# Perceiver layer on one core: finishing the first k chunk tile by tile

## The edit

In piece 3 of the first k chunk alone, TensorE computes tile 2's high and low products and then tile 3's, each tile with a signal of its own. ScalarE copies each tile when it is complete, VectorE adds each tile's other half in an instruction of its own, and the scores of tile 2 and of tile 3 wait for their own tile. All other pieces and chunks stay as they were.

```diff
@@ semaphores @@
+        k0_tile_done, k0_tile_part, k0_tile_stored = sem("k0_tile_done"), sem("k0_tile_part"), sem("k0_tile_stored")
@@ ScalarE @@
                 split_next(w, 2)
-                store_part(which, 0, w, 1)
-                split_next(w, 3)
+                if not which:
+                    store_part(which, 0, w, 1)
+                    split_next(w, 3)
+
+            for t, (done, count), part in ((2, (k0_tile_done, 1), k0_tile_part), (3, (w_used, 3 * PIECES), qk_part)):
+                act.wait_ge(done, count)
+                act.activation(kT[:, t, :], ps[:, SET_B + t - 2, 0:COLS // 2], ACT.Identity,
+                               bias=qk_bias[:, KT + t:KT + t + 1]).then_inc(part, 1)
+            split_next(2, 3)
@@ VectorE @@
             split(3, 2)
-            store_pair(1, 0, 1)
+            for t, (part, count), done in ((2, (k0_tile_part, 1), k0_tile_stored), (3, (qk_part, 4), qk_stored)):
+                dve.wait_ge(part, count)
+                dve.tensor_tensor(kT[:, t, :], kT[:, t, :], ps[:, SET_B + t - 2, COLS // 2:COLS], ALU.add)\
+                   .then_inc(done, 1)
@@ TensorE @@
             features_piece(2, 2)
-            features_piece(2, 3)
+            pe.wait_ge(w_hi_ready, PIECES * 2 + 4)
+            features_high(3, 0)
+            piece_ready(2, 3)
+            features_low(3, 0).then_inc(k0_tile_done, 1)
+            features_high(3, 1)
+            features_low(3, 1).then_inc(w_used, 1)
@@ TensorE, scores @@
             pe.wait_ge(qk_stored, 3)
             scores(0, 0, range(0, 2))
+            pe.wait_ge(k0_tile_stored, 1)
+            scores(0, 0, range(2, 3))
             pe.wait_ge(qk_stored, 4)
-            scores(0, 0, range(2, TILES))
+            scores(0, 0, range(3, TILES))
```

## The program it belongs to

```python
qkv = x @ attn_qkvw + attn_qkvb            # (2, 128, 2048) @ (2048, 6144)
qkv = qkv.reshape(B, S, 3, HEADS, hd)      # HEADS 32, hd 64
q = jnp.transpose(qkv[:, :, 0], (0, 2, 1, 3))
k = jnp.transpose(qkv[:, :, 1], (0, 2, 1, 3))
v = jnp.transpose(qkv[:, :, 2], (0, 2, 1, 3))
scores = jnp.einsum('bhqd,bhkd->bhqk', q, k) * scale
probs = jax.nn.softmax(scores, axis=-1)
ctx = jnp.einsum('bhqk,bhkd->bhqd', probs, v)
return ctx @ attn_ow + attn_ob
```

## The kernel as it stood

| | |
|---|---|
| measured, median of 3 runs | 587.63 us (587.42 to 588.22) |
| profiled execution, its own time | 587.73 us |
| its span in the profile | 585.9 us |
| TensorE busy (matmul) | 550.5 us, 94% |
| TensorE weight loads | 441.2 us, 75% |
| VectorE busy | 343.6 us, 59% |
| ScalarE busy | 269.4 us, 46% |
| mean granted TensorE clock | 0.999 |

### Its profile

How to read it: one execution, slowest core, us unless ns; L and a number is a source line. 1 busy time by engine, 2 the same in 40 slices (tenths; PEclk the granted TensorE clock), 3 DMA queues, 4 the chain that set the end, 5 groups by cost and what they waited for, 6 DMA issues and landing times.

```text
span 585.9 us, 7750 instructions
## 1 busy us (share of the span) xinstructions
PE 550.5 (94%) x2939; PEld 441.2 (75%) x2939; DVE 343.6 (59%) x429; ACT 269.4 (46%) x331; POOL 40.2 (7%) x32
## 2 busy tenths in 40 slices
PE   0599888999999999999999999999999999999997
PEld 0244335888888888888888888888888888987885
DVE  8485577755766444764447644476095586587420
ACT  0887456433466343564435644345153263542310
POOL 5000000003400000000000000000000000019000
PEclk9999999999999999999999999999999999999999
DMA  8999998995664455545555455564158411968210
GB/s 353 424 422 419 421 420 334 338 341 186 225 207 145 169 187 186 176 143 174 182 186 174 143 175 183 185 244 147 70 190 308 148 39 39 319 255 253 107 37 36
DMA packets 55568, 127.30 MB, mean 217 GB/s; under 512 B 3576, under 2 KB 37368, under 8 KB 50680
## 3 DMA queue, kind: packets, MB, share of 16 engines
q1 hardware_dynamic: 54960, 122.78, 58.8%
q0 software_dynamic: 576, 4.19, 1.9%
q10 hardware_dynamic: 8, 0.00, 0.0%
HBM read 124.86 MB, written 2.10 MB: 217 GB/s over the span
## 4 chain that ended last, share of the span: by engine, by line
PE 84%; DMA 9%; DVE 3%; ACT 1%; SPq 1%; issue 1%; ACTq 0%; DVEq 0%
PE ps L1014 44%; PE ps L1034 20%; PE ps L1044 10%; DMA ctx_raw<-ctx_pieces 6%; DMA raw<-qkv_pieces 3%; PE ps L956 2%; PE ps L1105 1%; PE ps L1128 1%; PE ps L1115 1%; PE ps L1220 1%; DVE quant_rows L590 1%; PE ps L970 1%; SPq L234 1%; PE ps L1234 1%; DVE rows L637 1%
## 5 line engine op out<-in xcount | busy, mean ns | idle before, releaser
L728 DVE TENSOR_TENSOR w_lo<-raw,w_hi 128x2048 fp32r<-128x2048 f32 x80 | 189.9, 2383 | 121.3 <-ACT w_hi L420 121.2
L420 ACT ACTIVATE w_hi<-raw 128x2048 fp32r<-128x2048 f32 (+1 forms) x84 | 155.8, 1859 | 188.8 <-PE ps L1014 118.3
L1014 PE MATMUL ps<-w_hi,xT 128*128 128x512 f32 x512 | 158.8, 391 | 2.3 <-ACT w_hi L420 2.1
L1034 PE MATMUL ps<-xT,w_hi 128*128 128x512 f32 x512 | 124.0, 394 | 0.0
L1014 PEld LDWEIGHTS ps<-w_hi,xT 128*128 128x128 f32 x512 | 95.8, 188 | 23.6 <-issue 1.8
L1034 PEld LDWEIGHTS ps<-xT,w_hi 128*128 128x128 f32 x512 | 93.9, 188 | 19.8 <-issue 0.5
L1014 PE MATMUL ps<-w_lo,xT 128*128 128x512 f32 x256 | 97.7, 389 | 0.0
L1044 PEld LDWEIGHTS ps<-xT,w_lo 128*128 128x128 f32 x512 | 65.6, 191 | 2.5
L1044 PE MATMUL ps<-xT,w_lo 128*128 128x256 f32 x512 | 66.4, 283 | 0.0
L956 PE MATMUL ps<-rows,soft 128*128 128x512 f16 x128 | 50.0, 391 | 8.4 <-ACT rows L361 6.6
L1014 PEld LDWEIGHTS ps<-w_lo,xT 128*128 128x128 f32 x256 | 48.1, 188 | 9.8
(11 more groups left out here) (114 smaller groups left out, 381.1 us busy)
## 6 DMA issues: line engine op xcount, KB each, us to landing
raw<-qkv_pieces SPq DMA_DIRECT2D x96, 512.0 KB, 4.8
ctx_raw<-ctx_pieces SPq DMA_DIRECT2D x32, 1024.0 KB, 16.6
raw<-ow_pieces SPq DMA_DIRECT2D x32, 512.0 KB, 4.5
raw<-base_pieces SPq DMA_DIRECT2D x32, 512.0 KB, 5.2
x<-x_in SPq DMA_DIRECT2D x2, 1024.0 KB, 9.8
out<-x SPq DMA_DIRECT2D x8, 256.0 KB, 4.2
raw<-aw_pieces SPq DMA_DIRECT2D x8, 136.0 KB, 2.1
rows<-v_bias_in POOLq DMA_DIRECT2D x1, 1024.0 KB, 7.0
```

Of the source, the lines that this page charges most:

```text
L420: act.activation(dst, src, ACT.Copy).then_inc(w_hi_ready, 1)
L728: dve.tensor_tensor(dst, src, hi, ALU.subtract).then_inc(w_ready, 1)
L1014: ins = pe.matmul(ps[:, first_bank + b, :], a[:, kt, tok], w[:, j, cols], start=kt == 0 and n == 0, stop=closes and kt == KT - 1 and n == ...
L1034: pe.matmul(ps[:, (SET_B if pair else SET_A) + t, :], w_hi[:, i, cols], xT[:, kt, :, :].rearrange("p a n -> p (a n)"), start=kt == 0, stop ...
```

## On the chip

Change in run time: -0.14%.

The changed kernel took 586.89 us (median of 22 runs, 586.49 to 588.04) beside 587.82 us for the kernel before in the same comparison (22 runs, 587.32 to 588.85). The ratio is 0.9986, 95% interval 0.9980 to 0.9992: about 0.8 us less, with 0.5 to 1.2 us inside the interval. The two medians differ by 0.93 us.

What follows compares the result with a forecast made beforehand. TensorE was taken to bound this part; last scores 0.7 us earlier plus 0.3 us from the halved batch gave a 1.0 us gain, so 586.6 us, range 586.1 to 587.4.

Steps and rivals of the forecast that it cites:

- TensorE bounds this part: From 98.6 us on the chain of waits is almost all matmuls, and the rest of the program follows TensorE.
- The last scores start 0.7 us earlier: End of first k chunk: one 0.45 us copy, one 0.38 us add, 0.1 us hand-overs remain; tile 3's scores start near 164.25.
- The last batch of scores is halved, 0.3 us: Tile 2's scores move into old idle time; half of the second batch's 0.64 us before the next features remains, 0.3 us gained.
- Reordering makes the room, and costs at most 0.1 us: Last piece: tile 2 completes about 2.8 us before tile 3, hiding its store and add; extra wide/narrow change costs at most 0.1 us.
- Nothing behind eats it: After the scores: transposes at 171.43 us have no wait ahead, VectorE's maxima move forward, ScalarE is free 0.4 us sooner.
- The forecast's way to the slower side: At the transposes, TensorE arrives before ScalarE's exponentials and loses more than gained: 587.9 us; slower by over 0.2% given 0.04.
- the sum of 1.0 us: End of first k chunk: 0.7 us from earlier scores plus 0.3 us from the halved batch, nearly the whole idle time.

## Review

### Why the prediction was right, and which sizes were off

The forecast was 586.6 us with a range of 586.1 to 587.4, a gain of 1.0 us that lies within 0.2%; measured was 586.89 us, ratio 0.9986. Of the 0.3 us between the two times, 0.2 come from the kernel before, whose median was 587.63 us when the forecast was made and 587.82 us in the comparison. The mechanism was right; three of its sizes were off.

**Main cause.** The time came from what stands between the last product of the k chunk and TensorE's next work. Before, that was two ScalarE copies (0.84 us), one VectorE add over two banks (0.69) and the scores of two tiles (0.71 to the next features). After, it is one copy (0.47), one add over half the columns (0.42) and the scores of one tile (0.49). TensorE's idle time fell from 1.00 to 0.15 us, and the stretch from the piece's first product to the next features from 7.92 to 7.09 us. That the stores do this and not the order of products was shown both ways: with the stores tile by tile and the products in their old order the stretch was 7.07 us and the ratio 0.9984 (0.9975 to 0.9993); with the new order of products and the old stores it was 7.95 us and 0.9996 (0.9987 to 1.0004). The intervals of the two ratios overlap a little, so it is the stretch that separates them.

**TensorE bounds this part, and time gained there is kept: right.** The chain after the stretch is the same length in both kernels. In the kernel before, the matmuls at 527 us stand in it as

```profile
527.34 5.49 PE ps L1014 x24
```

and in the changed one as

```profile
526.91 5.49 PE ps L1025 x24
```

From the first features behind the scores to here it is 527.34 - 165.66 = 361.68 us before and 526.91 - 165.19 = 361.72 us after. From the piece's first product to the last step of the chain, which starts at 582.38 us before and at 582.00 us after, it is 424.64 and 423.90 us: 0.74 of the 0.83 us reach the end in these two traces. With four more ScalarE copies put ahead of tile 3's own, TensorE's idle time rose by 1.46 us, and the way to the end became 1.46 us longer than in the kernel with the old order of products, whose trace also has no wait near 535 us. The median with the four copies was 588.70 us, but that alone is no proof of the size: four of its 11 runs had a lower granted clock (0.996 or 0.997), and the other seven had a median of 588.20 us.

**The last scores start 0.7 us earlier: right in kind, 0.63 us in size.** The forecast took half of each store: 0.45 us for the copy and 0.38 for the add. They measured 0.48 and 0.43 in the chain, and with 0.10 us of hand-overs the tail is 1.01 us where 0.93 was forecast. Before, the two copies took 0.84 us only because the second starts 0.37 us after the first; one alone takes 0.47. An add over half the columns costs more than half, as part of its time does not depend on the columns. The times of the kernel before could have told this: 0.69 us for 512 columns and 2.28 for 2048 are 1.04 ns a column, so 256 fewer columns save 0.27 us and leave 0.42, which is what it took. The Trainium skill, VectorE: DVE Perf Modes, section "The TRN2 errata — SBUF-src ops pay a fixed extra latency per instruction", gives the fp32 add as (N + 151) / 0.96 ns, an estimate of 0.424 us for 256 columns; the trace agrees with 0.42.

**The last batch of scores is halved, 0.3 us: right in kind, 0.22 us in size.** It fell from 0.71 us (8 matmuls) to 0.49 (4), which is 0.22 us: 0.055 us for each matmul left out, with 0.27 us that does not shrink with the batch. The batch of 12 ahead of it, 0.94 us in the timeline, fits the same line. With tile 2's scores held back until both tiles were stored, the batch took 0.71 us again, and the stretch was 7.41 us.

**Reordering makes the room, and costs at most 0.1 us: the room was not needed, the cost is 0.02 us.** The forecast tied tile 2's early completion (2.8 us ahead of tile 3, as measured) to the new order. With the order alone changed the piece took 5.59 us instead of 5.57. In the old order, tile 2 is complete 0.96 us ahead, as its low products come first anyway, and a copy of 0.47 us and an add of 0.42 fit into that: with that order TensorE's idle time was the same 0.15 us. So this step describes what happens, but the gain does not need it.

**Nothing behind eats it: right.** The transposes of the probabilities follow the low products without a wait in the changed kernel too (at 171.00 us), and VectorE's work on the first probabilities, 169.33 to 170.21 us, ends 0.6 us before them, as before (169.80 to 170.67 against 171.27). The forecast's way to the slower side was that ScalarE, freed later than TensorE gains, delivers the exponentials too late. ScalarE was indeed free only 0.34 us sooner (its next split starts 5.99 us after the piece's first product, 6.33 before). But the first four exponentials are done at 168.81 us, while VectorE takes up their sums at 169.13, right behind a split of the weights. The margin shrank from 0.80 us (168.80 and 169.60 before) to 0.32 and was enough.

So the sum of 1.0 us comes out as 0.63 + 0.22 - 0.02 = 0.83 us.

The Trainium skill, Perfetto Trace Analysis, section "Optimizing Scalar/DVE Operations", says that where ScalarE and VectorE are not saturated but cause bubbles on other engines, breaking up their instructions may let work be completed sooner. This case is one: the split copy and add cost VectorE 0.15 us of busy time (0.42 twice for 0.69), and took 0.85 us out of TensorE's idle time.

### What to carry to other kernels

Where the bounding engine waits for a store of several tiles, what counts is the part of the store behind its last product: store each tile by itself, and see first whether the existing order already completes one tile a store's length ahead of the next, as 0.96 us did here for 0.89 us of store. Halve an instruction only as far as its time grows with its size: take the slope from two sizes in the rows and keep the fixed part, for a batch of small matmuls too. Ask the same of each store that TensorE has no other work to hide; in the kernel before, TensorE waits for no store behind the first k chunk; its only later wait for VectorE is 0.19 us at 535 us, for an update of x.

### What the runs showed that was not expected

Holding tile 2's scores back until both tiles were stored made TensorE start 0.14 us after the add instead of 0.04, with two waits in a row ahead of one batch, the first of them met long before. What the 0.10 us are was not followed further.

A late stage moves by nearly as much as this change gains from trace to trace. At the place where TensorE takes up its first buffers again (about 535 us), it waits for VectorE's update of x in some traces and not in others. In the changed kernel:

```profile
530.74 3.37 DVE L736 TENSOR_TENSOR w_lo<-raw,w_hi 128x2048 fp32r<-128x2048 f32 x1
...
531.92 6.74 POOL L326 TENSOR_TENSOR x<-x,rows 128x512 f32<-128x512 f32 x2
...
534.03 1.27 DVE L945 TENSOR_TENSOR x<-x,ps 128x512 f32<-128x512 f32 x2
...
535.36 0.50 PE L1025 MATMUL ps<-w_hi,xT 128*128 128x512 f32 x1 [0.24 <-DVE x L945]
```

and with the old order of products, where VectorE came to the same split 0.66 us sooner:

```profile
530.08 3.37 DVE L736 TENSOR_TENSOR w_lo<-raw,w_hi 128x2048 fp32r<-128x2048 f32 x1
...
533.37 1.27 DVE L945 TENSOR_TENSOR x<-x,ps 128x512 f32<-128x512 f32 x2
```

That wait is 0.19 us before, 0.24 after, 0.43 with the order alone, 0.17 with the scores in one batch, and none in the other two experiments. Where it is there, the stage from the matmuls at 527 us to those at 558 us takes 30.45 to 30.73 us; where it is not, 29.96 and 29.99. The same split takes 3.37 us here, while GpSimd adds to x beside it, and 2.27 to 2.29 at most places. Running beside GpSimd's adds goes with longer splits, but not always: in the changed kernel, splits beside them took 4.24 and 5.97 us (from 144.12 and 149.02 us), 2.59 (from 528.22), the 3.37 shown, and 2.28 (from 535.23). What decides it is not shown. The half microsecond of the late stage and the 0.36 us by which whole traces were offset at the first weight product are why differences of 0.2 us were read from a stretch and not from the medians. Why VectorE arrives there at different times stays open.

With four more copies in the tail, four of 11 runs took 1.5 to 2.1 us more than the median of the other seven, at a mean granted clock of 0.996 or 0.997 where those had 0.999 or 1.000. Why is open as well.
